# One projection of a pair of heads moved one step later on TensorE, with its addition on VectorE and the split of its weights on GpSimd

**Trace summary.** One profiled execution on the slowest core, in us unless ns is written; L12 is line 12 of the kernel. 1 busy time (PEld: TensorE's weight loads), 2 busy tenths in 40 slices (PEclk: granted clock), 3 DMA queues, 4 the chain that ended last, 5 costly groups with the idle time before them and its releaser, 6 DMA issues.

```text
span 236.4 us, 4122 instructions; the slowest of 8 cores (230.2 to 236.4 us)
## 1 busy us (share of the span) xinstructions
PE 216.4 (92%) x1255; PEld 182.9 (77%) x1255; DVE 184.6 (78%) x390; ACT 171.0 (72%) x361; POOL 173.5 (73%) x234
## 2 busy tenths in 40 slices
PE   6599889989899999999899798999999998899983
PEld 6487768869687987879698687889698877688882
DVE  2758899959777998469777588698896977798954
ACT  2567999739965898649964699669974997399621
POOL 7439746999599976999499986999599996537400
PEclk9769999999999999999999999999999999999999
DMA  4358079435675189905892278704890299320211
GB/s 134 93 137 178 0 152 245 63 109 119 140 205 134 44 165 159 212 21 114 183 223 66 49 153 211 172 29 99 216 232 6 68 188 252 88 77 7 85 45 44
DMA packets 17397, 29.05 MB, mean 123 GB/s; under 512 B 2300, under 2 KB 7136, under 8 KB 17376
## 3 DMA queue, kind: packets, MB, share of 16 engines
q1 hardware_dynamic: 14944, 24.57, 46.2%
q10 hardware_dynamic: 2432, 4.23, 6.7%
HBM read 14.32 MB, written 0.31 MB: 62 GB/s over the span
## 4 chain that ended last, share of the span: by engine, by line
POOL 30%; PE 26%; ACT 14%; issue 11%; DVE 7%; DMA 5%; SPq 4%; ACTq 1%; POOLq 0%; DVEq 0%
PE ps L1034 8%; POOL k_lo L501 5%; DMA k_c<-k_hi 4%; ACT prb L614 4%; PE ps L1014 4%; ACT pT_hi L625 3%; PE ps L1001 3%; POOL o L511 3%; PE ps L955 3%; PE ps L957 3%; PE ps L956 3%; POOL w_raw L481 2%; SPq L350 2%; POOL k_hi L499 2%; POOL w_lo L473 2%
## 5 line engine op out<-in xcount | busy, mean ns | idle before, releaser
L792 DVE TENSOR_TENSOR pT_lo<-ps,pT_hi 128x256 fp32r<-128x256 f32 (+1 forms) x96 | 54.4, 593 | 15.7 <-ACT pT_hi L625 15.1
L781 DVE CUSTOM_DVE_ANT_0 prb<-ps,mask 128x1024 f32<-128x1024 f32 (+1 forms) x64 | 52.2, 817 | 12.6 <-PE ps L1001 12.3
L625 ACT ACTIVATE pT_hi<-ps 128x256 fp32r<-128x256 f32 (+1 forms) x96 | 47.8, 515 | 16.8 <-PE ps L1014 16.4
L614 ACT ACTIVATE prb<-prb,nmax 128x1024 f32<-128x1024 f32 (+1 forms) x64 | 53.0, 828 | 8.9 <-DVE nmax L781 7.8
L1014 PE MATMUL ps<-ident,prb 128*128 128x128 f32 x320 | 48.4, 274 | 4.4 <-ACT qk_st L608 2.7
L1014 PEld LDWEIGHTS ps<-ident,prb 128*128 128x128 f32 x320 | 37.9, 140 | 12.0 <-issue 3.9
L1034 PE MATMUL ps<-pT_hi,vv 128*128 128x256 f32 (+2 forms) x120 | 37.6, 330 | 0.0
L1034 PE MATMUL ps<-pT_lo,vv 128*128 128x256 f32 (+2 forms) x120 | 36.3, 325 | 0.0
L1001 PE MATMUL ps<-k_hi,q_zd 128*128 128x256 f32 (+1 forms) x96 | 29.8, 364 | 0.8 <-DVE nmax L781 0.5
L767 DVE SCALAR_TENSOR_TENSOR hid_lo<-h_st,rb,hid_hi 128x512 fp32r<-128x512 f32 x32 | 29.3, 920 | 0.0
L1001 PE MATMUL ps<-k_c,q_zd 128*128 128x256 f32 (+1 forms) x96 | 29.0, 356 | 0.0
(11 more groups left out here) (148 smaller groups left out, 492.3 us busy)
## 6 DMA issues: line engine op xcount, KB each, us to landing
w_raw<-w SPq DMA_DIRECT2D x16, 256.0 KB, 6.1
q_zd<-q_hi SPq DMA_DIRECT2D x15, 256.0 KB, 3.4
k_c<-k_lo SPq DMA_DIRECT2D x15, 256.0 KB, 4.7
k_c<-k_hi SPq DMA_DIRECT2D x15, 256.0 KB, 5.1
r_bc<-recip_rows ACTq DMA_DIRECT2D x15, 256.0 KB, 3.4
g_bc<-gate_rows SPq DMA_DIRECT2D x9, 256.0 KB, 5.5
q_zd<-q_lo SPq DMA_DIRECT2D x16, 128.0 KB, 3.5
wqk_raw<-w_qk SPq DMA_DIRECT2D x8, 128.0 KB, 4.6
```

The lines of the kernel that those rows point to most:

```text
L614: nc.scalar.activation(v, v, ACT.Exp, bias=nmax[:, m], scale=-1.0, accum_out=rsum[:, head % 4, slot:slot + 1]).then_inc(exp_done, 1)
L625: nc.scalar.activation(pT_view(pT_hi[head % 2], unit, c), chunk_view(unit, c), ACT.Copy).then_inc(t_hi, 1)
L781: nc.vector.tensor_tensor_reduce(prb[slot_of(unit)][:, :], score_view(unit), mask[:, NK - n:NK], 1.0, MASKED, ALU.add, ALU.min, nmax[:, m] ...
L792: nc.vector.tensor_tensor(pT_view(pT_lo[head % 2], unit, c), chunk_view(unit, c), pT_view(pT_hi[head % 2], unit, c).bitcast(F32), ALU.subt ...
```

**Old kernel.**

- time, median of 3 runs: 240.38 us (239.92 to 240.67)
- the profiled execution: 238.15 us, span of the slowest core 236.4 us
- spans of the 8 cores: 230.2 to 236.4 us
- granted TensorE clock of the cores, mean: 0.984 to 1.000
- busy: TensorE: 216.4 us (92%)
- busy: VectorE: 184.6 us (78%)
- busy: ScalarE: 171.0 us (72%)
- busy: GpSimd: 173.5 us (73%)

**Task.**

```python
dot = jnp.where(causal, jnp.einsum('bqhd,bkhd->bhqk', q, k), -jnp.inf)   # q, k scaled
att = jax.nn.softmax(dot, axis=-1)
out = jnp.einsum('bhqk,bkhd->bqhd', att, v).reshape(bs, n, h * hd)
return out @ w_u + b_u
...
x = x + attention(xn) + ffn(xn)     # x: (4, 1024, 128), fp32; 16 heads of 64; 8 experts of 512
```

**Change tried.** In pairs 1 to 6 the projection `out` of the pair before is issued behind the transposes of step 6 instead of those of step 5, ahead of the values; in step 5 the weighted sum of the pair's first head comes directly behind the transposes. Its place in the ring of banks moves with it. VectorE adds it in step 6 instead of step 5, so behind, no longer ahead of, the normalisation of that head. On GpSimd the split of `w_u` goes behind the splits of the next expert's `w_1` and of the head. The last pair keeps its order on TensorE and VectorE.

```diff
@@ aux_jobs
                     hidden[3:4],
-                    ([("out", it - 1)] if it else []) + [("pv", 2 * it)] + ([] if it else [("gates", 0)]) + more_qk[0:1],
-                    ([("v", v + 1)] if more_v else []) + more_qk[1:2] + [("y_first", it)],
+                    [("pv", 2 * it)] + ([] if it else [("gates", 0)]) + more_qk[0:1],
+                    ([("out", it - 1)] if it else []) + ([("v", v + 1)] if more_v else []) + more_qk[1:2] + [("y_first", it)],
                     [("y_second", it)] + more_qk[2:3]][u]
@@ GpSimd, loop over pairs
                 add_bias_part(it)
-                split_wu(it)
                 if nxt:
                     split_w1(it + 1)
                     split_head(2 * it)
+                split_wu(it)
                 if it % 2 and it // 2 + 2 < GROUPS:
@@ VectorE, loop over steps
-                    if u == (5 if it < PAIRS - 1 else 3) and it:
+                    if u == (6 if it < PAIRS - 1 else 3) and it:
                         add_out(it - 1)
                     if u == (5 if it < PAIRS - 1 else 7):
                         head_norm(2 * it)
```

**After the run.** The kernel now needs 3.4% more time.

The changed kernel takes 248.27 us (246.06 to 252.74), beside 240.52 us of the kernel before in the same series of runs: a ratio of 1.034, interval 1.027 to 1.041. Slower, by some 8 us. The ratio leaves out executions in the slower of two states that the chip shows with any kernel, the one of 252.74 us among them. Its profiled execution took 249.42 us, with spans of 237.9 to 247.6 us on the eight cores and a mean granted clock of 0.957 to 0.990.

What follows compares the result with a forecast made beforehand. TensorE was taken as nearly full (216.4 of 236.4 us), with a GpSimd loop of little slack behind it. Removing 2.5 us of waits, with some 1.6 us returning, left about 0.9 us: 240.4 to 239.5 us, range 237.7 to 241.4 us.

Steps and rivals of the forecast that it cites:

- 2.5 us of waits go: TensorE ahead of the projection, behind step 5's transposes: six waits for a PSUM bank, 2.5 us in all, were to vanish.
- 1.6 us of waits come back further on: In later TensorE steps waiting for copies or rings: some 1.6 us of the saved waits were to return.
- the head's normalisation comes about 1.3 us earlier: On VectorE: the head's normalisation, no longer behind the 0.68 us addition, was to come about 1.3 us earlier.
- the GpSimd loop has little slack: GpSimd splits and SyncE's spreads and weight loads: no GpSimd gap from the 3.26 us weights wait to a key split.
- moving the split of w_u costs nothing in it: On GpSimd: the 1.6 us weight split goes behind the head's split, both stay ahead of the keys; loop not shortened.
- The named way to slower: GpSimd's head split waits about 0.5 us on the projection in four to six pairs, delaying keys, copies and scores: 241.8 us.

**Why the prediction was wrong.**

Main cause, shown: in the changed order TensorE waits, in five pairs, 13.5 us for a PSUM bank that VectorE frees only behind the normalisation of a head, and that waits for the load of the reciprocals of the softmax sums. With this load's wait taken out of seven heads the changed kernel took 238.5 us instead of some 248 us, a ratio of 0.998 to the kernel before in the same series; the kernel before, with the same edit, took 238.4 us, a ratio of 0.985 in its own series. So at least 2 of the 3.4 per cent of loss hang on this load. The load was late in the kernel before too. What the change took away was mainly the room for it.

How much room: counting from the issue of the load (88.49 us before, 91.90 us after, in one pair each), TensorE reaches the key job at about 8.0 us in both. Before, the first matmul that needs the load's result is the expert's, at 8.7 us, and it can start 0.8 us after the normalisation starts; so a normalisation up to 7.9 us behind the issue costs nothing. After, it is the key job, at 7.9 us (99.8), which starts 1.7 us after the normalisation does (102.16 to 103.84 us); so only 6.2 us are free. In pairs 1 to 6 the normalisation starts 6.8 to 10.3 us behind the issue in the changed kernel's slowest core and 6.6 to 8.6 us in that of the kernel before. The old limit lay near the upper end of this range, the new one below its lower end. The load also landed somewhat later: over all eight cores and these six pairs the normalisation starts 7.8 us behind the issue on average, 7.2 us before. Why is not shown.

- That the weighted sum follows the transposes, that the projection's bank is free by then, and that so 2.5 us of waits go: right as a local statement, as no wait stands ahead of the projection any more. But worthless: with the load's wait taken out, where nothing else hides it, the changed kernel is still no faster than the kernel before (238.5 and 238.4 us); what was saved ahead of the projection came back at the key job and behind the copies of queries and keys.
- That 1.6 us of waits come back further on, behind the copies or in the ring: this was the step that failed. What came back was 13.5 us in the ring. The prediction worked out the new bank of the moved job alone, and the load of the reciprocals stands in none of its terms. In a ring, moving one item also gives another predecessor to the items between its old and its new place and to the four behind its new place; here the key job went from the bank of a finished copy to the bank of a chunk whose reader stands behind a load.
- That the head's normalisation comes about 1.3 us earlier: wrong. VectorE is ready for it 0.8 us earlier on average, counted from the issue of the load (5.3 to 6.2 us behind it, before 5.9 to 7.0 us, in the slowest cores). But it already sat idle ahead of it in the kernel before, 6.5 us in five waits, with the addition done, and what ended the wait was the load. In the pair shown the wait went from 1.45 to 4.08 us. Being ready earlier became idle time.
- That the GpSimd loop has little slack, and that moving the split of w_u costs nothing in it: the first half held in the kernel before. The second did not: with only this split moved the kernel before took 241.2 us, 1.2% more (0.5 to 2.0), and GpSimd waited 9.1 us for w_1 with nothing to fill the time. But with the projection moved as well, putting the split back made things no better (ratio 1.050 instead of 1.034), as it then waits 14.9 us for the projection.
- The named way to slower was GpSimd's head split waiting for the later projection, with 241.8 us. On no core of the changed kernel's profile did GpSimd wait for the projection there; it waited for the normalised head. The way exists: with the projection still later, behind the expert's first half, the head split waits 23.2 us for it and the kernel takes 260.1 us. Yet the measured loss did not come by it.

The clock adds to the loss. In the slowest core the wait of 3.50 us is followed by 6.2 us at a granted clock of 0.51, and the one of 4.04 us by 4.6 us at 0.52, so near the lower level of 1.2 GHz, where the matmuls of 512 columns follow each other every 0.43 us instead of every 0.23 us; one of 3.27 us by 4.5 us at 0.65; those of 1.75 and 0.95 us by none. An estimate of the shortfall is TensorE's busy time in these stretches by what is missing of the clock: 6.1 x 0.49 + 4.6 x 0.48 + 4.5 x 0.35 = 6.8 us. Part of it is offset by chance in this comparison: the execution of the kernel before ran its first stretch (6 to 18 us) at 0.72 with TensorE busy for 9.5 us, by the same estimate 2.7 us, the changed one at 1.00. The difference of the two spans, 11.2 us, is then about 8 us of waits in pairs 1 to 6 (15.4 against 7.4 us) and 3 to 4 us of clock. The Trainium skill, in "TensorE: Matmul & The Clock Gate", section "HAM oscillation — how this bites in real kernels", tells of the same pattern, TensorE waiting for a transfer and starting its next burst at the low clock; here the trace agrees, with 4.04 us of waiting and 0.52 behind it, though TensorE waits for the transfer only by way of the bank.

The bank and the remaining share are told apart by one run: with the key job put behind the expert's first half, ring and all else as changed, the ratio fell from 1.034 (1.027 to 1.041) to 1.017 (1.009 to 1.025), and of the 11.3 us of waits that the change had added ahead of these jobs, on average over the cores, 4.5 us went. So two fifths to a half is the bank; the rest stands ahead of the expert's matmul, which waits for the same load with 0.7 us less of other work ahead of it.

The other handle is the load. When SyncE held the second spread of a pair (896 KB, issued within 3 us of the load) until the load had landed, the changed kernel came back to 1.007 (0.999 to 1.015). On one core the load then always landed within 6.2 us, and VectorE had no wait ahead of the normalisation; 6.2 us is also the room worked out above. The Trainium skill, in "DMA: Bandwidth & Descriptors", section "Issuing engines are not separate DMA queues", says that transfers started by different engines run on the same 16 DMA engines and interleave. The runs agree: this load is issued by ScalarE, the spread by SyncE, and 256 KB took 3.0 us at best and 10.2 us beside the spread. That it still took up to 9.1 us on other cores with the spread held suggests that the spread isn't the only transfer beside it; what share each has was not measured, nor what the hold would be worth in the kernel before.

**What to carry to other kernels.**

When an item moves in a ring of buffers, work out the new predecessor of every item between its old and its new place and behind it, and for each ask what stands in front of the reader that frees it. An engine that sits idle ahead of an instruction for a reason that the profile doesn't name is to be traced to its loads before anything is moved ahead of it: being ready earlier for a late load is only more waiting. And a job on the bottleneck engine that needs nothing is worth more ahead of one that needs a late transfer, as the key job was ahead of the expert's matmul here.

**What the runs showed that was not expected.**

The load of 256 KB of broadcast reciprocals takes 3.0 us from issue to landing at best, a median of 3.4 us in the slowest core of the kernel before and 4.5 us in that of the changed one, and there 10.2 us at worst, with the four transfers of a spread issued on the other queue from 1.5 us ahead of it to 0.6 us behind it.

A wait of 4.04 us on TensorE was followed by 4.6 us at 0.52 of the clock, and in this core waits of 1.75 us and less were not followed by a fall. But the length of the wait doesn't settle it: on core 7 of the same execution TensorE waited 1.83 us up to 123.06 us, and within a microsecond of its restart the clock fell:

```profile
124.00:125.00 1.00, 1.00 (x5) 0.55 0.06 16
125.00:126.00 1.00, 1.00 (x4) 0.50 0.00 0
126.00:127.00 1.00, 1.00 (x4) 0.50 0.00 0
127.00:128.00 1.00, 1.00 (x8) 0.75 0.00 0
```

The eight cores differ in how often this hits: 9.2, 7.8, 11.2, 12.1, 14.4, 13.5, 9.5 and 8.3 us of the bank wait in one execution, of which the time shows only the slowest core, the sixth of these.
